# Expert matmuls of a mixture-of-experts layer: plain float32 in place of three float32r products

## The chip, the cores and the metric

## The reference, cut to what matters

Input x is (8, 512, 128). After a layer norm, two branches read the same xn: attention (16 query heads of 8, 8 key/value heads, with a memory term), and a mixture of experts with 8 experts of which each token uses two. Their product is added to x.

```
xn = _layernorm(x)
s  = attention(xn, Wq, Wk, Wv, memory, memory_norm, memory_weight)
logits = einsum('bth,eh->bte', xn, router_w);  top 2, softmax of the two
h1  = gelu(einsum('bth,efh->btef', xn, w1) + b1)      # h = 128, f = 512, e = 8
out = einsum('btef,ehf->bteh', h1, w2) + b2
g   = silu(sum over the two chosen experts of weight * out)
return x + s * g
```

## The kernel before

Tokens lie on 128 partitions in 32 tiles. A front part makes the layer norm, the router, q, k, v and the memory term; some of its matmuls are already plain float32: the query product at L879 (512 columns), the key product at L883 and the memory product at L896 (130 columns for each of four stationary slices of `sigma`). Every token is written twice, once for each of its two experts, into a list sorted by expert (`x_slots`, in HBM). The list is cut into 20 blocks of 512 slots; each half of 256 slots belongs to one expert.

The main part is `unit_loop`, steps 0 to 33. A step st works on several things at once, each engine following its own list written out by hand:

- attention of 32 units of four heads. TensorE writes 16 score tiles of 512 columns (`scores`, L925), from which VectorE takes maxima (L739); it turns the maxima (`turn_maxima`, L988), VectorE splits them in high and low part (L751, L753), SyncE writes them into rows of `q_stack` (L386, `m_hi`, `m_lo`), and in the next step TensorE makes 16 probability tiles (`probabilities`, L913; its first one of a step waits for these rows), ScalarE takes exponentials (L563), TensorE sums them with the values (`sums`, L937, plain float32, 32 stationary columns, four at once). The step after turns the sums back (`output`, L1008) and VectorE divides and adds them into `att` (L769, L771, L777).
- one block of the experts, in steps 4 to 23 (`f_on`), its second part in the step after (`y_on`, steps 5 to 24).

One block takes this way. SyncE loads weights, bias and x rows for the next block (`load_block`, five transfers), into one weight buffer `w_raw`, and waits before it until GpSimd has split the block before (`w_split`). GpSimd splits the weights into `w_hi` (L469) and `w_lo` (L472), both F32R. TensorE turns the x rows (L1072), ScalarE rounds them to `x_hi` (L589), VectorE makes `x_lo` (L787). `hidden(f)`, for each f of four: for each half three products of 256 columns, hi*hi, hi*lo and lo*hi (L953 to L955). ScalarE applies Gelu with the bias b1 (L598), between two table loads (L593, L601). VectorE rounds to `h_hi` (L801) and makes `h_lo` (L804), or GpSimd does for f in `POOL_TILES` (L476). `result(n, f)` accumulates in bank 2, again three products of 256 columns for each half (L971 to L973): y with the model dimension on partitions. ScalarE copies it with the bias b2 (L582), TensorE turns it (L1077) into bank 3, VectorE scales it by the gate (L782), and SyncE stores it to `y_slots` (L357). At the end of a step stand hidden(0), a score, the turn of the maxima, a score, hidden(1), sums, hidden(2), a score, hidden(3), a score, result(0); results 1 to 3 stand at the start of the next step.

After step 24 GpSimd gathers the rows of `y_slots` back with 64 indirect transfers (L487), the second 32 of which add, in the list of steps 25, 27 and 29. ScalarE applies silu at step 31 once all have landed, and the last steps and the output follow.

## Time and profile before

| | |
|---|---|
| median of 3 runs (lowest, highest) | 700.61 us (699.42 to 700.88) |
| span of the profiled execution, first to last instruction | 699.5 us |
| TensorE busy | 621.1 us, 89% (3524 matmul passes) |
| VectorE busy | 552.3 us, 79% |
| ScalarE busy | 476.9 us, 68% |
| GpSimd busy | 385.4 us, 55% |

The profile gives no time of the profiled execution besides its span; the median of the runs lies 1.1 us above that. PE is TensorE, DVE VectorE, ACT ScalarE, POOL GpSimd, SP SyncE (SPq: transfers that it issues). Start times count from the first instruction. The printed duration of a matmul includes the time until its last result is written, so that successive ones overlap.

### The profile page before, as it was taken

To read this page: it belongs to the slowest core of one execution; us is meant where nothing else is said; L and a number is where in the kernel's file an instruction comes from. 1 tells how busy PE (TensorE), PEld (TensorE's weight loads), DVE (VectorE), ACT (ScalarE), POOL (GpSimd) and SP (SyncE) were. 2 spreads that over 40 slices of the span, in tenths; PEclk is the share of its full clock that TensorE was granted. 3 is DMA by queue.
4 is the path that set the end of the run, shared out by engine and by line. 5 is a ranking of instruction groups with operands and counts; after the bars stand their busy time and mean duration, and the time that the engine had idled before them with its cause. 6 is when DMAs were issued, how large, how long until landed. Compare 5 with 4: busy or idle time off the path is not lost.

```text
span 699.5 us, 12292 instructions
## 1 busy us (share of the span) xinstructions
PE 621.1 (89%) x3524; PEld 376.5 (54%) x3524; DVE 552.3 (79%) x1114; ACT 476.9 (68%) x930; POOL 385.4 (55%) x284
## 2 busy tenths in 40 slices
PE   0846589997999999999999999999999999999945
PEld 0723344445666666666666666666666644444412
DVE  5686688765888888888888888888888878888816
ACT  4625316664878788877878887787888756666664
POOL 4427757535355664445566444556654427778840
PEclk9969859998999999999999999999999999999987
DMA  8927642223373133433323333332333012234213
GB/s 245 238 59 217 172 139 69 63 90 100 113 211 92 56 95 101 116 104 97 90 57 94 99 115 104 97 95 63 93 92 116 29 38 77 77 51 60 36 23 120
DMA packets 59371, 70.02 MB, mean 100 GB/s; under 512 B 14528, under 2 KB 43456, under 8 KB 59328
## 3 DMA queue, kind: packets, MB, share of 16 engines
q1 hardware_dynamic: 51648, 61.07, 30.5%
q0 software_dynamic: 7680, 8.43, 5.7%
q8 instruction: 20, 0.33, 0.2%
q14 instruction: 23, 0.19, 0.1%
HBM read 45.28 MB, written 23.67 MB: 99 GB/s over the span
## 4 chain that ended last, share of the span: by engine, by line
PE 57%; DVE 14%; POOL 12%; issue 6%; DMA 5%; SPq 3%; ACT 1%; DVEq 0%; POOLq 0%; ACTq 0%
PE ps L925 13%; PE ps L913 11%; POOL xs L487 11%; PE ps L937 10%; DVE neg_max L739 5%; PE ps L953 3%; PE ps L971 3%; PE ps L972 3%; PE ps L973 3%; PE ps L954 3%; PE ps L955 3%; DMA k_rows<-k_split 2%; DVE att L777 1%; PE ps L1077 1%; PE ps L1072 1%
## 5 line engine op out<-in xcount | busy, mean ns | idle before, releaser
L739 DVE TENSOR_REDUCE neg_max<-ps 128x1 f32<-128x512 f32 x512 | 333.5, 684 | 74.2 <-PE ps L925 73.6
L563 ACT ACTIVATE probs<-ps 128x512 f32<-128x512 f32 x512 | 277.6, 604 | 151.6 <-PE ps L913 150.7
L925 PE MATMUL ps<-k_zero,q_stack 128*128 128x512 f32 x512 | 218.0, 439 | 11.8 <-DVE neg_max L739 9.5
L913 PE MATMUL ps<-q_stack,k_zero 128*128 128x512 f32 x512 | 209.6, 429 | 15.5 <-ACT probs L563 10.3
L476 POOL TENSOR_TENSOR h_lo<-scratch,h_hi 128x512 fp32r<-128x512 f32 x40 | 51.7, 1292 | 175.5 <-DVE h_hi L801 175.5
L913 PEld LDWEIGHTS ps<-q_stack,k_zero 128*128 128x128 f32 x512 | 97.9, 192 | 91.3 <-ACT probs L563 73.1
L925 PEld LDWEIGHTS ps<-k_zero,q_stack 128*128 128x128 f32 x512 | 98.9, 195 | 76.5 <-DVE neg_max L739 60.6
L937 PE MATMUL ps<-probs,v_pair 128*32 128x512 f32 x1024 | 136.9, 607 | 0.7 <-ACT probs L563 0.7
L472 POOL TENSOR_TENSOR w_lo<-scratch,w_hi 128x1024 fp32r<-128x1024 f32 x40 | 95.5, 2387 | 3.1
L487 POOL DMA_INDIRECT xs<-y_slots,slots x64 | 80.1, 1252 | 20.5 <-issue 18.8
L469 POOL TENSOR_TENSOR w_hi<-scratch,consts 128x1024 fp32r<-128x1024 f32 x40 | 76.7, 1918 | 21.5 <-DMA scratch<-x_slots 18.6
L598 ACT ACTIVATE scratch<-ps,bias 128x256 f32<-128x256 f32 x160 | 64.5, 470 | 15.8 <-PE ps L955 13.7
L455 POOL DMA_INDIRECT x_slots<-xn,slots x64 | 62.9, 983 | 19.8 <-issue 18.9
L801 DVE CAST h_hi<-scratch 128x512 fp32r<-128x512 f32 x80 | 47.5, 594 | 0.0
L953 PE MATMUL ps<-x_hi,w_hi 128*128 128x256 f32 x160 | 47.0, 294 | 0.0
L971 PE MATMUL ps<-h_hi,w_hi 128*128 128x256 f32 x160 | 46.7, 292 | 0.0
L972 PE MATMUL ps<-h_lo,w_hi 128*128 128x256 f32 x160 | 45.7, 286 | 0.0
L973 PE MATMUL ps<-h_hi,w_lo 128*128 128x256 f32 x160 | 45.6, 285 | 0.0
L954 PE MATMUL ps<-x_lo,w_hi 128*128 128x256 f32 x160 | 45.0, 281 | 0.0
L955 PE MATMUL ps<-x_hi,w_lo 128*128 128x256 f32 x160 | 44.9, 281 | 0.0
L937 PEld LDWEIGHTS ps<-probs,v_pair 128*32 128x32 f32 x1024 | 20.2, 108 | 42.6 <-issue 31.5
L953 PEld LDWEIGHTS ps<-x_hi,w_hi 128*128 128x128 f32 x160 | 30.1, 188 | 17.7 <-ACT scratch L598 16.8
(113 smaller groups left out, 692.6 us busy)
## 6 DMA issues: line engine op xcount, KB each, us to landing
scratch<-in_w_experts SPq DMA_DIRECT2D x40, 512.0 KB, 3.6
x_slots<-q_stack SPq DMA_DIRECT2D x20, 258.0 KB, 7.4
scratch<-x_slots SPq DMA_DIRECT2D x20, 258.0 KB, 4.5
y_slots<-scratch SPq DMA_DIRECT2D x20, 256.0 KB, 2.2
q_stack<-q_rows SPq DMA_DIRECT2D x128, 36.0 KB
q_rows<-q_split SPq DMA_DIRECT2D x16, 256.0 KB
xs<-in_x SPq DMA_DIRECT2D x8, 256.0 KB, 5.0
k_rows<-k_split SPq DMA_DIRECT2D x16, 128.0 KB
```

The source lines that it names most:

```text
L469: pool.tensor_tensor(w_hi[:, :, w], w_raw[:, :, w], ones[:, 0:1].unsqueeze(2).to_broadcast([P, 2, FF]), ALU.mult).then_inc(w_hi_ready, 1)
L472: pool.tensor_tensor(w_lo[:, :, w], w_raw[:, :, w], w_hi[:, :, w].bitcast(F32), ALU.subtract)\
L487: pool.indirect_dma_start(out=xs[:, t, :], out_offset=None, in_=y_slots, in_offset=bass.IndirectOffsetOnAxis(ap=slots[:, k, t:t + 1], axis=0),
L563: A.activation(probs[:, n % 8, :], ps[:, score_bank(st, n), :], ACT.Exp, scale=SCALE).then_inc(p_ready, 1)
L739: V.tensor_reduce(neg_max[:, st % 2, 4 * j + c:4 * j + c + 1], ps[:, max_bank(st, n), :], AX.X, ALU.max, negate=True).then_inc(max_ready, 1)
L913: T.matmul(ps[:, score_bank(st, n), :], k_zero[:, (st // 2) % 2, j, P * c:P * (c + 1)], q_stack[:, st % 4, :], start=True, stop=True).then ...
L925: T.matmul(ps[:, max_bank(st, n), :], q_stack[:, st % 4, P * c:P * (c + 1)], k_zero[:, (st // 2) % 2, j, :], start=True, stop=True).then_i ...
L937: ins = T.matmul(ps[32 * j:32 * j + 32, 6, :], v_pair[:, (st // 2) % 2, c, VW * j:VW * j + 32], probs[:, 4 * (c % 2) + j, :], start=(c == ...
L953: T.matmul(ps[:, 2 + f % 2, r], w_hi[:, h, w], x_hi[:, r], start=True, stop=False)
L971: T.matmul(ps[:, 2, r], w_hi[:, h, w], h_hi[:, f, r], start=(f == 0 and h == 0), stop=False)
L972: T.matmul(ps[:, 2, r], w_hi[:, h, w], h_lo[:, f, r], start=False, stop=False)
L973: ins = T.matmul(ps[:, 2, r], w_lo[:, h, w], h_hi[:, f, r], start=False, stop=(f == FT - 1 and h == 1))
```

## The change

The expert matmuls read plain float32 operands, and nothing is split any more: `w_hi`, `w_lo`, `x_hi`, `x_lo`, `h_hi`, `h_lo` go, with the instructions of GpSimd, VectorE and ScalarE that make them. The weights get two buffers (`w_even` and `w_odd`), and the wait ahead of a load is for the result of the block before the last, none for block 1. `hidden(f)` has one matmul for each half. `result(n, f)` is turned round: the stationary part is a slice of 128 slots of `h_f32`, the moving part 128 columns of the weights, so that y comes out with the slots on partitions; there is no turn of y, and no copy by ScalarE. Its bias b2 is added by two matmuls with `ones` against `b2_row`, a buffer of zeros whose first row is loaded (one transfer more for each expert). The turns of x write bank 3 in place of 2, and VectorE reads y from bank 2. The diff, cut (buffers, names of semaphores and the host's preparation of arrays left out):

```diff
...
-        w_raw = scratch[:, 0:2048].rearrange("p (h w) -> p h w", h=2)
+        scratch = sb("scratch", [P, 5640])
+        w_even = scratch[:, 0:2048].rearrange("p (h w) -> p h w", h=2)
+        w_odd = sb("w_odd", [P, 2, 2 * FF])
+        w_of = (w_even, w_odd)
...
             def load_block(st, n, experts):
                 for h, e in enumerate(experts):
-                    sp.dma_start(w_raw[:, h], w_experts[bass.ds(e, 1)].rearrange("a p w -> p (a w)"))\
+                    sp.dma_start(w_of[(st - FIRST_BLOCK) % 2][:, h], w_experts[bass.ds(e, 1)].rearrange("a p w -> p (a w)"))\
                       .then_inc(block_in[(st - FIRST_BLOCK) % 2], 16)
                     sp.dma_start(bias[:, (st - FIRST_BLOCK) % 2, h, :],
-                                 b_experts[bass.ds(e, 1)].rearrange("a p w -> p (a w)")).then_inc(block_in[(st - FIRST_BLOCK) % 2], 16)
+                                 b1_experts[bass.ds(e, 1)].rearrange("a p w -> p (a w)")).then_inc(block_in[(st - FIRST_BLOCK) % 2], 16)
+                    sp.dma_start(b2_row[0:1, (st - FIRST_BLOCK) % 2, h, :], b2_experts[bass.ds(e, 1)])\
+                      .then_inc(block_in[(st - FIRST_BLOCK) % 2], 16)
...
                             sp.wait_ge(mem_used, BATCH)
-                        else:
-                            sp.wait_ge(w_split, n * 2)
+                            sp.wait_ge(setup, 5)
+                        elif st > FIRST_BLOCK:
+                            sp.wait_ge(y_psum, n - 1)
                         load_block(st + 1, n, experts)
...
+            pool.memset(b2_row[:], 0.0).then_inc(setup, 1)
...
                                             in_=xn[:, t, :], in_offset=None).then_inc(scattered[k], 16)
 
             def step(st, t, batch, half):
-                if has_block(st - FIRST_BLOCK):
-                    n = t - FIRST_BLOCK
-
-                    pool.wait_ge(block_in[(st - FIRST_BLOCK) % 2], half(2 - FIRST_BLOCK) * BLOCK_IN)
-                    for k, w in enumerate((slice(0, FF), slice(FF, 2 * FF))):
-                        if st > FIRST_BLOCK:
-                            if k == 0:
-                                pool.wait_ge(h_psum, n * FT)
-                            else:
-                                pool.wait_ge(y_psum, n)
-                        pool.tensor_tensor(w_hi[:, :, w], w_raw[:, :, w], ones[:, 0:1].unsqueeze(2).to_broadcast([P, 2, FF]),
-                                           ALU.mult).then_inc(w_hi_ready, 1)
-                        pool.wait_ge(w_hi_ready, n * 2 + (k + 1))
-                        pool.tensor_tensor(w_lo[:, :, w], w_raw[:, :, w], w_hi[:, :, w].bitcast(F32), ALU.subtract)\
-                            .then_inc(w_split, 1)
-                    for f in POOL_TILES:
-                        pool.wait_ge(h_hi_ready, n * 4 + (f + 1))
-                        pool.tensor_tensor(h_lo[:, f, :], h_f32[:, f, :], h_hi[:, f, :].bitcast(F32),
-                                           ALU.subtract).then_inc(h_lo_pool, 1)
-
                 if st % 2 == 0 and has_unit(st + 2):
                     if st >= 2:
...
                         if st - 2 >= 1:
                             act.wait_ge(o_psum, t - 2)
                         A.copy(pv_sb[:], ps[:, 6, :]).then_inc(pv_copied, 1)
-                    if c == 1 and has_block(st - FIRST_BLOCK - 1):
-                        act.wait_ge(y_psum, n)
-                        if st - FIRST_BLOCK - 1 >= 1:
-                            act.wait_ge(yt_psum, n - 1)
-                        for h in range(2):
-                            r = slice(HS * h, HS * (h + 1))
-                            ins = A.activation(y_sb[:, r], ps[:, 2, r], ACT.Identity,
-                                               bias=bias[:, (st - FIRST_BLOCK - 1) % 2, h, FT:FT + 1])
-                        ins.then_inc(y_copied, 1)
                     if c == 2 and has_block(st - FIRST_BLOCK):
                         act.wait_ge(xt_psum, n + 1)
-                        if st > FIRST_BLOCK:
-                            act.wait_ge(y_psum, n)
-                        A.copy(x_hi[:], ps[:, 2, :]).then_inc(x_hi_ready, 1)
+                        A.copy(x_cols[:], ps[:, 3, :]).then_inc(x_cols_ready, 1)
                     if a_on:
                         exps(st - 1, t - 1, c, (2, 3))
                 if has_block(st - FIRST_BLOCK):
                     A.activation(warm[:, 0:1], eps[:], ACT.Gelu)
+                    if st > FIRST_BLOCK:
+                        act.wait_ge(y_psum, n)
                     for f in range(FT):
                         act.wait_ge(h_psum, n * 4 + (f + 1))
                         for h in range(2):
...
                             .rearrange("p t (j r d) -> p t j r d", j=4, r=2)[:, :, :, g % 2, :]
                         V.tensor_tensor(part, part, o_tmp[:], ALU.add).then_inc(att_ready, 1)
                     if c == 2 and has_block(st - FIRST_BLOCK - 1):
-                        dve.wait_ge(yt_psum, n)
+                        dve.wait_ge(y_psum, n)
                         if st - FIRST_BLOCK - 1 >= 1:
                             dve.wait_ge(y_stored, (n - 1) * 16)
-                        V.tensor_tensor(y_rows, ps[:, 3, :].rearrange("p (q d) -> p q d", q=4),
+                        V.tensor_tensor(y_rows, ps[:, 2, :].rearrange("p (q d) -> p q d", q=4),
                                         x_rows[:, (st - FIRST_BLOCK - 1) % 2, :, DM:XW].to_broadcast([P, 4, DM]), ALU.mult)\
                          .then_inc(yt_ready, 1)
-                    if c == 3 and has_block(st - FIRST_BLOCK):
-                        dve.wait_ge(x_hi_ready, n + 1)
-                        V.tensor_tensor(x_lo[:], ps[:, 2, :], x_hi[:].bitcast(F32), ALU.subtract).then_inc(x_lo_ready, 1)
                     if no_block(st):
                         if c < 3 and has_unit(st):
                             maxima(st, t, range(6 + 4 * c, 8 + 4 * c))
...
-                def hidden(f):
-
-                    dve.wait_ge(h_ready, n * 4 + (f + 1))
-                    V.tensor_copy(h_hi[:, f, :], h_f32[:, f, :]).then_inc(h_hi_ready, 1)
-                    if f not in POOL_TILES:
-                        dve.wait_ge(h_hi_ready, n * 4 + (f + 1))
-                        V.tensor_tensor(h_lo[:, f, :], h_f32[:, f, :], h_hi[:, f, :].bitcast(F32),
-                                        ALU.subtract).then_inc(h_lo_ready, 1)
-
...
-                    maxima(st + 1, t + 1, (0, 1))
-                if f_on:
-                    if st > FIRST_BLOCK:
-                        dve.wait_ge(y_psum, n)
-                    hidden(0)
-                    hidden(1)
-                if b_on:
-                    maxima(st + 1, t + 1, (2,))
-                if f_on:
-                    hidden(2)
-                    hidden(3)
-                if b_on:
-                    maxima(st + 1, t + 1, (3,))
+                    maxima(st + 1, t + 1, range(4))
...
                     w = slice(P * f, P * (f + 1))
                     for h in range(2):
                         r = slice(HS * h, HS * (h + 1))
-                        T.matmul(ps[:, 2 + f % 2, r], w_hi[:, h, w], x_hi[:, r], start=True, stop=False)
-                        T.matmul(ps[:, 2 + f % 2, r], w_hi[:, h, w], x_lo[:, r], start=False, stop=False)
-                        ins = T.matmul(ps[:, 2 + f % 2, r], w_lo[:, h, w], x_hi[:, r], start=False, stop=True)
+                        ins = T.matmul(ps[:, 2 + f % 2, r], w_of[(st - FIRST_BLOCK) % 2][:, h, w], x_cols[:, r], start=True, stop=True)
                     ins.then_inc(h_psum, 1)
 
-                def result(n, f):
-
-                    if f in POOL_TILES:
-                        k = len(POOL_TILES)
-                        pe.wait_ge(h_lo_pool, n * k + (POOL_TILES.index(f) + 1))
-                    else:
-                        k = FT - len(POOL_TILES)
-                        pe.wait_ge(h_lo_ready, n * k + (f - sum(g < f for g in POOL_TILES) + 1))
+                def result(n, par, f):
+
+                    pe.wait_ge(h_ready, n * 4 + (f + 1))
                     w = slice(FF + P * f, FF + P * (f + 1))
-
-
-                    for h in range(2):
-                        r = slice(HS * h, HS * (h + 1))
-                        T.matmul(ps[:, 2, r], w_hi[:, h, w], h_hi[:, f, r], start=(f == 0 and h == 0), stop=False)
-                        T.matmul(ps[:, 2, r], w_hi[:, h, w], h_lo[:, f, r], start=False, stop=False)
-                        ins = T.matmul(ps[:, 2, r], w_lo[:, h, w], h_hi[:, f, r], start=False,
-                                       stop=(f == FT - 1 and h == 1))
+                    if f == 0:
+                        for h in range(2):
+                            T.matmul(ps[:, 2, HS * h:HS * (h + 1)], ones, b2_row[:, par, h, :].unsqueeze(1).to_broadcast([P, 2, DM]),
+                                     start=(h == 0), stop=False)
+                    for q in range(4):
+                        r = slice(P * q, P * (q + 1))
+                        ins = T.matmul(ps[:, 2, r], h_f32[:, f, r], w_of[par][:, q // 2, w], start=False,
+                                       stop=(f == FT - 1 and q == 3))
                     if f == FT - 1:
                         ins.then_inc(y_psum, 1)
...
                         pe.wait_ge(block_in[(st - FIRST_BLOCK) % 2], half(2 - FIRST_BLOCK) * BLOCK_IN)
                         if st > FIRST_BLOCK:
-                            pe.wait_ge(y_copied, n)
+                            pe.wait_ge(h_ready, n * 4)
                         for q in range(4):
-                            ins = T.transpose(ps[:, 2, P * q:P * (q + 1)], x_rows[:, (st - FIRST_BLOCK) % 2, q, 0:DM], ident)
+                            ins = T.transpose(ps[:, 3, P * q:P * (q + 1)], x_rows[:, (st - FIRST_BLOCK) % 2, q, 0:DM], ident)
                         ins.then_inc(xt_psum, 1)
-                    if c == 2 and y_on:
-                        pe.wait_ge(y_copied, n)
-                        for q in range(4):
-                            ins = T.transpose(ps[:, 3, P * q:P * (q + 1)], y_sb[:, P * q:P * (q + 1)], ident)
-                        ins.then_inc(yt_psum, 1)
...
                 if f_on:
-                    pe.wait_ge(w_split, n * 2 + 1)
-                    pe.wait_ge(x_lo_ready, n + 1)
+                    pe.wait_ge(x_cols_ready, n + 1)
                     if st > FIRST_BLOCK:
                         pe.wait_ge(yt_ready, n)
                     hidden(0)
...
                 if f_on:
                     pe.wait_ge(h_ready, n * 4 + 3)
-                    pe.wait_ge(w_split, n * 2 + 2)
-                    result(n, 0)
+                    result(n, (st - FIRST_BLOCK) % 2, 0)
...
```

## Rows read from the trace of the kernel before

**Rows 1.** Busy times by stretch: stretch, length, engines (instructions), clock, DMA, GB/s
```profile
300.00:400.00 100.00, 98.55 (x623) 65.71 (x620) 84.07 (x143) 80.32 (x159) 54.17 (x32) 1.00 0.32 95
```

**Rows 2.** TensorE's timeline: start, duration in us, line, operation, tiles, shape, count; turns
```profile
157.01 0.28 PE L988 MATMUL ps<-consts,neg_max 128*16 128x128 f32 x1
...
184.72 0.28 PE L988 MATMUL ps<-consts,neg_max 128*16 128x128 f32 x1
...
551.19 0.28 PE L988 MATMUL ps<-consts,neg_max 128*16 128x128 f32 x1
```

**Rows 3.** Timeline of GpSimd, ahead of the gather
```profile
572.12 0.31 POOL L440 COPY v_pair<-values 128x144 f32<-128x144 f32 x1 [13.35 <-PE ps L937]
```

**Rows 4.** TensorE's timeline: the pause at 167, a step from 299.85, one later place
```profile
167.17 0.79 PE L913 MATMUL ps<-q_stack,k_zero 128*128 128x512 f32 x1 [5.12 <-DMA q_stack<-m_lo]
...
299.85 0.60 PE L1072 MATMUL ps<-consts,scratch 128*128 128x128 f32 x4
300.29 0.60 PE L1077 MATMUL ps<-consts,scratch 128*128 128x128 f32 x4
...
302.74 0.50 PE L913 MATMUL ps<-q_stack,k_zero 128*128 128x512 f32 x1
303.08 0.39 PE L925 MATMUL ps<-k_zero,q_stack 128*128 128x512 f32 x1
...
305.43 0.40 PE L925 MATMUL ps<-k_zero,q_stack 128*128 128x512 f32 x1
305.67 0.28 PE L953 MATMUL ps<-x_hi,w_hi 128*128 128x256 f32 x1
...
306.38 0.40 PE L925 MATMUL ps<-k_zero,q_stack 128*128 128x512 f32 x1
306.74 0.28 PE L988 MATMUL ps<-consts,neg_max 128*16 128x128 f32 x1
...
307.10 0.28 PE L953 MATMUL ps<-x_hi,w_hi 128*128 128x256 f32 x1
...
310.65 0.40 PE L925 MATMUL ps<-k_zero,q_stack 128*128 128x512 f32 x1
311.01 0.35 PE L971 MATMUL ps<-h_hi,w_hi 128*128 128x256 f32 x1
...
319.02 0.50 PE L913 MATMUL ps<-q_stack,k_zero 128*128 128x512 f32 x1
319.62 0.50 PE L925 MATMUL ps<-k_zero,q_stack 128*128 128x512 f32 x1
...
542.78 0.49 PE L913 MATMUL ps<-q_stack,k_zero 128*128 128x512 f32 x1
543.74 0.50 PE L925 MATMUL ps<-k_zero,q_stack 128*128 128x512 f32 x1 [0.46 <-DVE neg_max L739]
```

**Rows 5.** TensorE's timeline in the front part, plain float32
```profile
63.11 0.94 PE L896 MATMUL ps<-memb,scratch 128*128 128x130 f32 x7
63.89 1.02 PE L879 MATMUL ps<-xnT,wqp 128*128 128x512 f32 x2
...
64.32 0.59 PE L879 MATMUL ps<-xnT,wqp 128*128 128x512 f32 x1
```

**Rows 6.** VectorE's timeline: the addition into att
```profile
541.51 1.57 DVE L777 TENSOR_TENSOR att<-att,o_tmp 128x128 f32<-128x128 f32 x1
...
561.91 0.29 DVE L777 TENSOR_TENSOR att<-att,o_tmp 128x128 f32<-128x128 f32 x1
```

**Rows 7.** SyncE's timeline in step 4: issues of transfers
```profile
159.38 0.38 SPq L333 DMA_DIRECT2D scratch<-in_w_experts  x1
...
161.39 0.43 SPq L340 DMA_DIRECT2D scratch<-x_slots  x1
...
162.55 0.54 SPq L386 DMA_DIRECT2D q_stack<-m_lo  x1
```

**Rows 8.** Busy times by stretch, behind the pause (columns as in rows 1)
```profile
167.00:173.30 6.30, 6.13 (x21) 5.45 (x22) 1.56 (x3) 2.86 (x5) 4.08 (x2) 0.50 0.14 34
```

More of the change, by code:

```diff
@@ L123, in max_bank, with build @@
     return n % 4 if u == 0 else n % 2
-def build(nc, x, wq, wk, wv_router, mem_block, mem_weight, w_experts, b_experts, consts_in, out):
+def build(nc, x, wq, wk, wv_router, mem_block, mem_weight, w_experts, b1_experts, b2_experts, consts_in, out):
     ctx = ExitStack()
@@ L187, in build @@
         o_tmp = sb("o_tmp", [P, TPB, 4, DH])
-        scratch = sb("scratch", [P, 6152])
-        w_raw = scratch[:, 0:2048].rearrange("p (h w) -> p h w", h=2)
+        scratch = sb("scratch", [P, 5640])
+        w_even = scratch[:, 0:2048].rearrange("p (h w) -> p h w", h=2)
+        w_odd = sb("w_odd", [P, 2, 2 * FF])
+        w_of = (w_even, w_odd)
         x_rows = scratch[:, 2048:2048 + 2 * 4 * XW].rearrange("p (b q d) -> p b q d", b=2, q=4)
         h_f32 = scratch[:, 3080:3080 + 2048].rearrange("p (b s) -> p b s", b=4)
-        y_sb = scratch[:, 5128:5128 + BS]
-        y_rows = scratch[:, 5640:5640 + BS].rearrange("p (q d) -> p q d", q=4)
-        bias = sb("bias", [P, 2, 2, FT + 1])
-        w_hi = sb("w_hi", [P, 2, 2 * FF], F32R)
-        w_lo = sb("w_lo", [P, 2, 2 * FF], F32R)
-        x_hi = sb("x_hi", [P, BS], F32R)
-        x_lo = sb("x_lo", [P, BS], F32R)
-        h_hi = sb("h_hi", [P, FT, BS], F32R)
-        h_lo = sb("h_lo", [P, FT, BS], F32R)
+        y_rows = scratch[:, 5128:5128 + BS].rearrange("p (q d) -> p q d", q=4)
+        bias = sb("bias", [P, 2, 2, FT])
+        b2_row = sb("b2_row", [P, 2, 2, DM])
+        x_cols = sb("x_cols", [P, BS])
         q_neg, q_exp, q_tanh, sigma = (
@@ L1061, in step @@
                     if c == 0 and y_on:
-                        result(n - 1, 1)
-                        result(n - 1, 2)
+                        result(n - 1, (st - FIRST_BLOCK - 1) % 2, 1)
+                        result(n - 1, (st - FIRST_BLOCK - 1) % 2, 2)
                     if c == 1 and o_on:
@@ L1085, in step @@
                     if c == 0 and y_on:
-                        result(n - 1, 3)
+                        result(n - 1, (st - FIRST_BLOCK - 1) % 2, 3)
                     if a_on and 1 <= c < 3:
@@ L1170 @@
         "w_experts": w_experts,
-        "b_experts": b_experts,
+        "b1_experts": b1_experts,
+        "b2_experts": a["ffn_b2"],
         "consts": consts,
```

16 lines of the change are left out of this document (5 added, 11 removed).

## The prediction

> **What bounds the kernel now.** After the page's busy shares (table above) I read the busy times by stretch [rows 1]: inside the stage that the change touches (steps 4 to 24) TensorE is busy 98.55 of 100 us at a granted clock of 1.00, VectorE 84, ScalarE 80, and GpSimd, which splits the weights, 54. So removing work from GpSimd, VectorE or ScalarE gains nothing by itself; it gains only where TensorE now waits for one of them. The steps are marked by one instruction, the turn of the maxima at L988 [rows 2]: from 184.72 to 551.19 lie 18 steps of 20.36 us each. The step before them is longer, 157.01 to 184.72 = 27.71 us. Behind the stage the end follows it at a fixed distance: GpSimd's last copy of values waits for the last sums of step 24 [rows 3], and the gather of the 64 slot lists starts behind it in GpSimd's order; so what a step gains or loses goes into the time in full.
>
> Inside a step I read TensorE's timeline [rows 4], going by the distance from start to start, since the printed durations overlap. A float32r product of 256 columns takes 0.118 us (six from 305.67 to 306.38), one of 512 columns 0.23 (305.43 to 305.67), a turn of 128 columns 0.11 (four from 299.85 to 300.29). TensorE runs its list nearly without pause, with the following exceptions. (a) 319.02 to 319.62: 0.60, where the like pair at 302.74 to 303.08, also just behind the sums, takes 0.34; so 0.27 is a wait for VectorE's maxima. The last such place, 542.78 to 543.74, has 0.96 - 0.34 = 0.62. (b) 306.38 to 307.10 is 0.72 for a score, the turn and a score, where 0.23 + 0.11 + 0.23 = 0.57 is their own time: 0.15 of waiting. (c) 310.65 to 311.01 is 0.36 where 0.23 is due: 0.13, for the second-to-last Gelu. (d) Once, 5.12 us at 167.17, for the rows of the maxima.
>
> **The change, part by part.** What plain float32 costs on TensorE is shown in the kernel's front part at the same clock [rows 5]. Each such matmul is two passes in the trace: the query product of 512 columns is listed as x2, and its passes start 64.32 - 63.89 = 0.43 us apart. The memory product, 130 columns with a 128-column stationary part that changes each time, takes (63.89 - 63.11) / 7 = 0.112 us a pass. So 256 columns: 0.43 / 2 = 0.215 a pass (an estimate between those two rows); 128 columns: 0.112 (the 130-column row is as good as that shape, its reloads included).
>
> 1. First matmul (hidden): per block 24 float32r products become 8 float32 ones, 16 passes. 16 x 0.215 - 24 x 0.118 = 3.44 - 2.83 = +0.61 us.
> 2. Second matmul (result), turned round: 24 products become 4 (f) x 4 (q) = 16 of 128 columns, 32 passes. 32 x 0.112 - 2.83 = +0.75 us.
> 3. The bias of the second layer, until now free inside ScalarE's copy of y, becomes two matmuls of 256 columns with ones: 4 x 0.215 = +0.86 us.
> 4. The four turns of y go: -0.44 us.
>
> Sum +1.78 us per block, all of it in TensorE's list, times 20 blocks: +35.6 us. Bounds: with passes of 256 columns at the 130-column price scaled, 0.22, it is +37.8; with the 128-column pass at 0.1075 (a quarter of 0.43) +32.7. I keep 35.6.
>
> The Trainium skill speaks against this change: FP8 and Floating Point Precision, section TensorE Precision Notes, says that true float32 takes four passes through the array, against three products here. By that rule a matmul costs four times the float32r product of the same columns; the trace has two listed passes at twice the time, 0.86 for 512 columns against 4 x 0.23 = 0.92. By rule the sum would be some 12 us more (worked out under the rivals).
>
> 5. GpSimd's splitting of weights and hidden values goes, and VectorE's h_hi, h_lo and x_lo. What TensorE gets of it is wait (a). It comes about so: VectorE's addition into att takes 1.57 us while GpSimd runs its tensor operations, and 0.29 when GpSimd has none, 20 us later in the same run [rows 6]; the next maxima queue behind it, and the score waits for them. 1.28 us less is more than the 0.27 to 0.62 that the score waits, so I take the whole wait as gone, 0.5 on average over the 18 steps between these places: -9.0 us. Bounds 0 and -0.6 x 18 = -10.8.
> 6. Waits (b) and (c): the hidden products that stand ahead of the turn and of the result get longer by 0.15 each, VectorE and ScalarE don't, so both waits fill with work: -0.28 x 20 = -5.6 us. Bounds 0 and that.
> 7. Step 4's wait (d). SyncE held the loads of block 1 until GpSimd had split block 0 (159.38), so that they went out just ahead of m_hi and m_lo, which landed behind them, 4.6 us after m_lo's issue at 162.55 [rows 7, 4]. In the changed code the load at step 4 waits for nothing (the other weight buffer is empty), so it leaves some 9 us earlier, and the rows land well before TensorE, which comes later by parts 1 to 3, wants them. -5.1 us. After that pause the granted clock was 0.50 for 6.3 us with TensorE busy 6.13 [rows 8]; without the pause these run in half the time: -3.1. Together -8.2 us, bounds 0 and that. It agrees with the long step: 27.71 - 20.36 = 7.4.
> 8. SyncE issues 7 instead of 5 transfers per block, 0.50 us each (159.38 to 161.39 is four) [rows 7]. For block 0 its x rows end the wait of the first turns in step 4, so +1.0 us once. In later steps x rows are needed most of a step later; m_hi and m_lo stand behind the block's loads in SyncE's list, which is the second rival.
> 9. ScalarE's two copies of y, the x rounding turned into a plain copy, the later y multiplication on another bank: off the path, since TensorE is late with everything these wait for. If that cover is gone (TensorE ahead), ScalarE's y copies would be a gain more, not a cost. The added memset on GpSimd lies in its idle time before the statistics.
>
> Sum on the profiled execution's span of 699.5 us: +35.6 - 9.0 - 5.6 - 8.2 + 1.0 = +13.8, so 713.3. The median of the runs, 700.61, lies 1.1 above the span; I add that: 714.4 us. A step should take 20.36 + 1.78 - 0.5 - 0.28 = 21.36 us.
>
> **The rivals.** (A) The waits don't go: other waits (a Gelu that the next hidden product needs, the exponentials behind the table load) take their place. Speaks for it: the order of TensorE's list is fixed, and any late operand stops it. Against: every engine but TensorE gets work taken away. Price: parts 5 and 6 back, +14.6: 729 us.
> (B) The rows of the maxima come late in every step. From the turn at 306.74 to the end of result(0), 311.01 + 0.71, lie 5.0 us now; changed, three longer hidden products, the bias and the result less the waits make about 6.2. Against that stand two issues (1.2, as from 161.39 to 162.55 [rows 7]), the casts ahead of them (some 0.5, my estimate), and a landing that took 4.6 when the loads were just ahead: 6.3. If SyncE's loads move back by their two added issues, it is late by about 1 us in 18 steps: +18, 732 us. It decides from the point where the loads end behind the turn; the y store that they follow comes earlier by the four turns and wait (a), which speaks against.
> (C) Faster: the extra 0.1 us at each change between the sums and other products (0.34 against 0.23 behind the sums [rows 4], and as much ahead of them) is not TensorE's own but a wait for exponentials and maxima. Then the relieved engines would remove it too: about 1.1 us a step over eight places, 22 us in all, and the time is 714.4 - 22 = 692. It ends on the other side once it is worth more than 0.7 us a step. Against: the gap is there at every such place that I looked at, whatever ScalarE and VectorE are doing then.
> (D) A float32 matmul costs four float32r products of its columns: hidden 8 x 4 x 0.118 - 2.83 = +0.94, result 16 x 4 x 0.059 - 2.83 = +0.94, bias +0.94, less 0.44: 2.38 a block, 12 us more: 726. The rows of the front part [rows 5] speak against. The page of the Trainium skill named above, FP8 and Floating Point Precision, section TensorE Precision Notes, says this.
> (E) Step 4 keeps its wait, for another transfer: +8.2, 723 us.
>
> **How the numbers follow.** Forecast 714.4: 0.60, with 706 to 721 as its own range. (A) 0.15, (B) 0.08, (C) 0.04, (D) 0.04, (E) 0.07; 0.02 for a result within 0.2% of before, about what a measurement of this kernel can tell from no change. Leaving out (C), the smallest-priced part below 706 and most of (B), the range is 706 to 729. Slower by over 0.2%: 0.94; the same 0.02; faster 0.04, case (C).
>
> **What would show it.** The distance of the turns at L988 near 21.4 us; hidden passes 0.215 and result passes 0.112 apart; the att addition at 0.3 us in all steps; no pause and no half clock at the first block; TensorE busy in the stage still above 98%. I am wrong if the distance stays at 20.4 (then TensorE's list was not the bound, or float32 costs less), or if pauses on m_lo appear in each step.

## The result, and the profile after

The changed kernel takes 715.32 us (median of 4 runs, 713.24 to 715.80), the kernel before 700.18 beside it: ratio 1.0214, 95% interval 1.0196 to 1.0232. It is slower by 15 us; the forecast was 714.4. A second set of runs gave 714.19 us, ratio 1.0176 (1.0155 to 1.0197). The profiled execution took 714.88 us with a span of 712.7.

The page of the changed kernel, busy times of the engines in us:

```profile
PE 645.8 (91%) x3524; PEld 396.2 (56%) x3524; DVE 456.1 (64%) x974; ACT 463.0 (65%) x890; POOL 164.3 (23%) x165
```

VectorE lost 96 us of work and GpSimd 221, and the kernel is slower: only TensorE, 25 us busier, counts. Busy times by stretch of the changed kernel (columns as in rows 1):

```profile
300.00:400.00 100.00, 100.00 (x584) 66.87 (x581) 57.87 (x103) 73.50 (x142) 0.62 (x2) 1.00 0.32 94
```

Against [rows 1] TensorE went from 98.55 to 100.00 of 100 us, with 584 listed passes where there were 623. TensorE's timeline of the changed kernel: the three turns that answer to [rows 2], the place of the old pause, and parts of a step (L857 and L869 scores, L897 hidden, L906 bias, L910 result, L925 the turn of the maxima):

```profile
158.83 0.27 PE L925 MATMUL ps<-consts,neg_max 128*16 128x128 f32 x1
...
164.29 1.05 PE L910 MATMUL ps<-scratch 128*128 128x128 f32 x8
165.10 0.47 PE L857 MATMUL ps<-q_stack,k_zero 128*128 128x512 f32 x1
...
180.06 0.27 PE L925 MATMUL ps<-consts,neg_max 128*16 128x128 f32 x1
...
289.83 1.03 PE L897 MATMUL ps<-x_cols,scratch 128*128 128x256 f32 x4
290.50 0.58 PE L869 MATMUL ps<-k_zero,q_stack 128*128 128x512 f32 x1
290.92 1.02 PE L906 MATMUL ps<-b_row,consts 128*128 128x256 f32 x4
291.78 1.05 PE L910 MATMUL ps<-scratch 128*128 128x128 f32 x8
...
292.91 0.40 PE L869 MATMUL ps<-k_zero,q_stack 128*128 128x512 f32 x1
...
300.19 0.50 PE L857 MATMUL ps<-q_stack,k_zero 128*128 128x512 f32 x1
300.52 0.39 PE L869 MATMUL ps<-k_zero,q_stack 128*128 128x512 f32 x1
...
306.52 1.03 PE L897 MATMUL ps<-x_cols,w_odd 128*128 128x256 f32 x4
307.20 0.58 PE L869 MATMUL ps<-k_zero,q_stack 128*128 128x512 f32 x1
307.62 0.27 PE L925 MATMUL ps<-consts,neg_max 128*16 128x128 f32 x1
307.65 0.48 PE L869 MATMUL ps<-k_zero,q_stack 128*128 128x512 f32 x1
307.96 1.02 PE L897 MATMUL ps<-x_cols,w_odd 128*128 128x256 f32 x4
...
562.79 0.27 PE L925 MATMUL ps<-consts,neg_max 128*16 128x128 f32 x1
```

A pass that follows a plain float32 one is listed with a start that lies within it, so sums are read over a whole run of passes. The bias: 291.78 - 290.92 = 0.86 for four passes of 256 columns, 0.215 each. Result: 292.91 - 291.78 = 1.13 for eight passes of 128 columns and a score of 0.23, so 0.112 a pass. Hidden: 307.96 - 306.52 = 1.44 for four passes (0.86), a score, the turn and a score (0.57), so nothing is left of wait (b). Behind the sums 300.52 - 300.19 = 0.33, wait (a) is gone. Wait (c) would now stand ahead of the bias; the bias starts 290.92 - 289.83 = 1.09 behind hidden(3), which is four passes (0.86) and a score (0.23), so it is gone too. From the turn of step 4 to that of step 5 no row has a wait: the pause of [rows 4] is gone, and with it the stretch at half clock. Busy times by stretch of the changed kernel in that step:

```profile
160.00:185.00 25.00, 25.00 (x146) 16.85 (x146) 14.06 (x26) 18.05 (x38) 0.31 (x1) 1.00 0.30 87
```

The span in four parts, by the turns:

| stretch | before | after | change | forecast |
|---|---|---|---|---|
| start to the turn of step 4 | 157.01 | 158.83 | +1.8 | +1.0 (part 8) |
| step 4 | 27.71 | 21.23 | -6.5 | -6.7 (1.78 - 0.28 - 8.2) |
| 18 steps | 366.47 | 382.73 | +16.3 | +18.0 (18 x 1.0) |
| the rest | 148.31 | 149.91 | +1.6 | +1.5 (one block) |

A step takes 382.73 / 18 = 21.26 us, forecast 21.36. The other rows that answer to those of before, from the timelines of VectorE, GpSimd and SyncE:

```profile
554.19 0.29 DVE L745 TENSOR_TENSOR att<-att,o_tmp 128x128 f32<-128x128 f32 x1
```

```profile
585.60 0.31 POOL L437 COPY v_pair<-values 128x144 f32<-128x144 f32 x1 [41.24 <-PE ps L881]
```

```profile
153.70 0.38 SPq L326 DMA_DIRECT2D w_odd<-in_w_experts  x1
...
160.41 0.53 SPq L382 DMA_DIRECT2D q_stack<-m_lo  x1
...
304.73 0.37 SPq L326 DMA_DIRECT2D scratch<-in_w_experts  x1
...
307.77 0.38 SPq L335 DMA_DIRECT2D scratch<-x_slots  x1
308.64 0.60 SPq L382 DMA_DIRECT2D q_stack<-m_hi  x1
```

The addition into att takes 0.29 us in a step where [rows 6] had 1.57. GpSimd's last copy still waits for the last sums [rows 3], 13.5 us later. In step 4 the loads go out at 153.70, 5.7 us earlier than in [rows 7]. In a steady step they are through 0.5 us ahead of m_hi (308.15 against 308.64).

### The profile page after: what moved, and what is told of

The parts are those of the page before. It is cut to its first block, busy times and chain, and to the rows that moved or that the text cites. A ratio compares the mean times of both kernels' runs of the same rounds, so it can differ in the third digit from the quotient of the medians.

```text
span 712.7 us, 11943 instructions
## 1 busy us (share of the span) xinstructions
PE 645.8 (91%) x3524; PEld 396.2 (56%) x3524; DVE 456.1 (64%) x974; ACT 463.0 (65%) x890; POOL 164.3 (23%) x165
## 4 chain that ended last, share of the span: by engine, by line
PE 69%; POOL 11%; DVE 7%; DMA 4%; issue 4%; SPq 3%; ACT 2%; POOLq 0%; DVEq 0%; ACTq 0%
PE ps L857 15%; PE ps L881 14%; PE ps L869 13%; POOL xs L464 11%; PE ps L897 10%; PE ps L910 10%; PE ps L906 2%; DVE neg_max L707 2%; DMA k_rows<-k_split 2%; PE ps L945 2%; PE ps L1009 1%; PE ps L813 1%; DMA xs<-y_slots,slots 1%; DMA xs<-in_x 1%; SPq L296 1%
## 5 line engine op out<-in xcount | busy, mean ns | idle before, releaser
L869 PE MATMUL ps<-k_zero,q_stack 128*128 128x512 f32 x512 | 222.6, 451 | 6.1 <-DVE neg_max L707 3.4
L857 PE MATMUL ps<-q_stack,k_zero 128*128 128x512 f32 x512 | 214.1, 438 | 9.9 <-ACT probs L540 9.6
L857 PEld LDWEIGHTS ps<-q_stack,k_zero 128*128 128x128 f32 x512 | 97.8, 192 | 88.5 <-ACT probs L540 75.4
L869 PEld LDWEIGHTS ps<-k_zero,q_stack 128*128 128x128 f32 x512 | 98.1, 193 | 66.2 <-DVE neg_max L707 48.3
L437 POOL COPY v_pair<-values 128x144 f32<-128x144 f32 (+1 forms) x16 | 5.5, 346 | 455.9 <-PE ps L881 447.5
L897 PE MATMUL ps<-x_cols,w_odd 128*128 128x256 f32 x160 | 42.1, 386 | 0.0
L897 PE MATMUL ps<-x_cols,scratch 128*128 128x256 f32 x160 | 42.1, 386 | 0.0
L910 PEld LDWEIGHTS ps<-scratch 128*128 128x128 f32 x320 | 40.4, 192 | 2.2
L910 PEld LDWEIGHTS ps<-w_odd,scratch 128*128 128x128 f32 x320 | 40.4, 192 | 2.2
L910 PE MATMUL ps<-scratch 128*128 128x128 f32 x320 | 40.5, 275 | 0.0
L910 PE MATMUL ps<-w_odd,scratch 128*128 128x128 f32 x320 | 40.5, 275 | 0.0
L897 PEld LDWEIGHTS ps<-x_cols,w_odd 128*128 128x128 f32 x160 | 29.6, 190 | 12.5 <-ACT scratch L566 8.4
L897 PEld LDWEIGHTS ps<-x_cols,scratch 128*128 128x128 f32 x160 | 29.6, 190 | 12.5 <-ACT scratch L566 8.4
```

Of the source, the lines that this page charges most:

```text
L857: T.matmul(ps[:, score_bank(st, n), :], k_zero[:, (st // 2) % 2, j, P * c:P * (c + 1)], q_stack[:, st % 4, :], start=True, stop=True).then ...
L869: T.matmul(ps[:, max_bank(st, n), :], q_stack[:, st % 4, P * c:P * (c + 1)], k_zero[:, (st // 2) % 2, j, :], start=True, stop=True).then_i ...
L897: ins = T.matmul(ps[:, 2 + f % 2, r], w_of[(st - FIRST_BLOCK) % 2][:, h, w], x_cols[:, r], start=True, stop=True)
L910: ins = T.matmul(ps[:, 2, r], h_f32[:, f, r], w_of[par][:, q // 2, w], start=False, stop=(f == FT - 1 and q == 3))
```

## The experiments

### Undoing parts of the change

**The result not turned round**: plain float32 and two weight buffers as in the change, but the result in its old orientation, the bias inside ScalarE's copy, y turned back.

```diff
+                            ins = A.activation(y_sb[:, r], ps[:, 2, r], ACT.Identity,
+                                               bias=bias[:, (st - FIRST_BLOCK - 1) % 2, h, FT:FT + 1])
...
-                    if f == 0:
-                        for h in range(2):
-                            T.matmul(ps[:, 2, HS * h:HS * (h + 1)], ones, b2_row[:, par, h, :].unsqueeze(1).to_broadcast([P, 2, DM]),
-                                     start=(h == 0), stop=False)
-                    for q in range(4):
-                        r = slice(P * q, P * (q + 1))
-                        ins = T.matmul(ps[:, 2, r], h_f32[:, f, r], w_of[par][:, q // 2, w], start=False,
-                                       stop=(f == FT - 1 and q == 3))
+                    for h in range(2):
+                        r = slice(HS * h, HS * (h + 1))
+                        ins = T.matmul(ps[:, 2, r], w_of[par][:, h, w], h_f32[:, f, r], start=(f == 0 and h == 0),
+                                       stop=(f == FT - 1 and h == 1))
...
+                        for q in range(4):
+                            ins = T.transpose(ps[:, 3, P * q:P * (q + 1)], y_sb[:, P * q:P * (q + 1)], ident)
```

> The changed kernel, with the turning round of the second matmul undone, still on plain float32: 8 matmuls of 256 columns for each block instead of 16 of 128, y with the model dimension on partitions, the bias inside ScalarE's copy, and the four turns of y back. If TensorE's list sets the step, a block costs 16 x 0.215 - 32 x 0.111 = -0.11 us for the products, -0.86 for the bias and +0.44 for the turns, in all -0.53 us: a step of about 20.7 and a span of about 702. If the chain copy, turn, multiplication puts a wait into the list, the step stays at 21 or above and the span at 710 or above.

Measured: 699.74 us, ratio 0.9972 (0.9953 to 0.9990). Turns of the maxima, TensorE's timeline:

```profile
179.18 0.27 PE L926 MATMUL ps<-consts,neg_max 128*16 128x128 f32 x1
...
550.08 0.27 PE L926 MATMUL ps<-consts,neg_max 128*16 128x128 f32 x1
```

370.90 / 18 = 20.61 us a step, 0.66 less than in the changed kernel. By the prediction's prices turning round costs 0.14 for the result, 0.86 for the bias and gives 0.44 for the turns: 0.56. So plain float32 without the turning round is worth a little (0.3%), and that not in the steady steps: these are 0.25 us longer than before (20.36), and what makes up for it is step 4, which fell from 27.71 to 179.18 - 158.59 = 20.59 us (the turn ahead of it stands at 158.59). What makes the change slower is the result turned round, and of that the bias.

**The bias on VectorE**: b2 loaded to all partitions, added by VectorE as it reads y, no bias matmuls.

```diff
-                    sp.dma_start(b2_row[0:1, (st - FIRST_BLOCK) % 2, h, :], b2_experts[bass.ds(e, 1)])\
+                    sp.dma_start(b2_row[:, (st - FIRST_BLOCK) % 2, h, :],
+                                 b2_experts[bass.ds(e, 1)].partition_broadcast(P).rearrange("p a d -> p (a d)"))\
...
+                        V.tensor_tensor(y_rows.rearrange("p (h q) d -> p h q d", h=2),
+                                        ps[:, 2, :].rearrange("p (h q d) -> p h q d", h=2, q=2), b2, ALU.add).then_inc(y_chain, 1)
+                        dve.wait_ge(y_chain, n)
...
-                    if f == 0:
-                        for h in range(2):
-                            T.matmul(ps[:, 2, HS * h:HS * (h + 1)], ones, b2_row[:, par, h, :].unsqueeze(1).to_broadcast([P, 2, DM]),
-                                     start=(h == 0), stop=False)
```

> The changed kernel, with one part undone: the two bias matmuls go, and VectorE adds the bias (loaded to all partitions) to y ahead of the gate, one operation of about 0.7 us more in a step. If TensorE's list sets the step, each block loses 4 passes of 0.215 = 0.86 us, a step falls from 21.26 to about 20.4 and the span by 17 us to about 695.5, a little below the kernel before. If VectorE's longer list or the larger bias transfers take over as the bound, the span stays above 703.

Measured: 715.30 us, ratio 1.0216 (1.0184 to 1.0249): no gain, a clear miss. The passes are gone, but waits that the changed kernel doesn't have are there. TensorE's and SyncE's timelines of one step:

```profile
309.81 0.27 PE L924 MATMUL ps<-consts,neg_max 128*16 128x128 f32 x1
...
316.42 0.49 PE L860 MATMUL ps<-q_stack,k_zero 128*128 128x512 f32 x1 [0.96 <-DMA q_stack<-m_lo]
```

```profile
307.68 0.37 SPq L326 DMA_DIRECT2D scratch<-in_w_experts  x1
...
310.82 0.38 SPq L336 DMA_DIRECT2D scratch<-x_slots  x1
311.24 0.63 SPq L382 DMA_DIRECT2D q_stack<-m_hi  x1
311.93 0.54 SPq L382 DMA_DIRECT2D q_stack<-m_lo  x1
```

The y store now waits for one VectorE operation more, and the loads, which follow it in SyncE's order, begin 2.13 us ahead of the turn of the maxima (307.68 and 309.81), where the changed kernel has 2.89 (304.73 and 307.62). So they end (311.20) 1.4 us behind the turn, the rows go out right behind them, and TensorE, which waits for these, starts 4.5 us after m_lo's issue (311.93 to 316.42). This is rival (B). The point named for it, loads that end behind the turn, does not decide, though: in the changed kernel they end 0.5 us behind it as well (308.15 and 307.62), without a wait. There m_hi goes out 1.0 us behind the turn (308.64), here 1.4 (311.24); the larger part is the landing, which in the steady steps of the changed kernel takes 1.8 to 3.2 us from m_lo's issue.

**The same, with the rows of the maxima ahead of the loads in every step**, to tell that reading from another (VectorE's added work holds the step):

```diff
-                if no_block(st):
-                    maxima_rows()
-                    block()
-                else:
-                    block()
-                    maxima_rows()
+                maxima_rows()
+                block()
```

> The changed kernel with the bias added by VectorE, as in the earlier version, and with the rows of the maxima issued ahead of the block's loads in every step. Theory (the bias passes are on the path, and what they gave back was eaten by TensorE waiting for the rows behind the larger loads): steps without waits, 21.27 - 0.86 = 20.4 us each, so 18 x 0.87 less than 713.6, some 697 us, and no idle time of TensorE ended by the rows of the maxima. Rival (the rows are late for another reason, or VectorE's added work is what holds the step): steps stay at 21.3 us and the time at 715.

Measured: 699.55 us, ratio 0.9981 (0.9962 to 1.0001). The turns stand at 181.02 and 548.52, 367.50 / 18 = 20.42 us a step, 0.84 less than in the changed kernel: the four bias passes (0.86). TensorE doesn't wait for the rows any more. The same edit that was worth nothing is worth 15 us with the rows issued first. The rows first without the bias edit were not tried on the changed kernel; its steady steps have no wait for the rows that this could remove.

**Step 4's load held back again**, in the changed kernel, until two hidden tiles of block 0 are done:

```diff
                         elif st > FIRST_BLOCK:
                             sp.wait_ge(y_psum, n - 1)
+                        else:
+                            sp.wait_ge(h_psum, 2)
```

> The changed kernel, with SyncE's loads of block 1 in step 4 held until the second hidden product is done, about as late as in the kernel before. If the pause at the first block came from the rows of the maxima standing behind these loads, it comes back, about 4 us long since TensorE arrives later now, and perhaps a stretch at half clock behind it: +4 to +8 us, a span of 717 to 721. If the pause went for another reason (TensorE simply arriving later), the span stays at 711 to 714.

Measured: 716.61 us, ratio 1.0215 (1.0198 to 1.0233). The pause is back in its old place. Timelines of TensorE and SyncE, step 4:

```profile
167.77 0.50 PE L859 MATMUL ps<-q_stack,k_zero 128*128 128x512 f32 x1 [1.88 <-DMA q_stack<-m_lo]
```

```profile
160.93 0.37 SPq L326 DMA_DIRECT2D w_odd<-in_w_experts  x1
...
164.93 0.53 SPq L384 DMA_DIRECT2D q_stack<-m_lo  x1
```

The step grew by 2.1 us, less than expected: the rows landed 2.8 us after the issue of m_lo, not 4.6 as in [rows 4, 7]. Place and cause of part 7 hold; the 5.12 us belong to the old timing.

**GpSimd kept busy** in the changed kernel with splits that nobody reads (a multiplication d_hi, a subtraction d_lo of two SBUF tensors, twice a block).

```diff
+                        pool.tensor_tensor(d_hi[:], src, ones[:, 0:1].unsqueeze(2).to_broadcast([P, 2, FF]),
+                                           ALU.mult).then_inc(d_chain, 1)
+                        pool.wait_ge(d_chain, n * 2 + (k + 1))
+                        pool.tensor_tensor(d_lo[:], src, d_hi[:].bitcast(F32), ALU.subtract).then_inc(d_done, 1)
```

> The changed kernel, with GpSimd kept busy: in each step it does the four tensor operations that split the weights before, on idle data and into buffers that nobody reads. If the wait of the score for the maxima went because GpSimd no longer holds up VectorE's addition, the addition is at 1.1 to 1.6 us again and the wait comes back in part or in full: +0.2 to +0.5 us a step, a span of 717 to 722. If the wait went because TensorE comes later in its longer list, the addition gets slow again but the span stays at 711 to 714.

Measured: 715.69 us, ratio 1.0201 (1.0184 to 1.0218), and the addition kept to 0.29 to 0.34 us. This refutes "any work of GpSimd slows it", not the collision: in every step the addition came in the last 0.02 to 0.20 us of d_hi. The two engines' timelines, of a step in which it came 0.18 us before the end of d_hi (171.51):

```profile
171.33 0.33 DVE L764 TENSOR_TENSOR att<-att,o_tmp 128x128 f32<-128x128 f32 x1
```

```profile
169.62 1.89 POOL L470 TENSOR_TENSOR d_hi<-xs,consts 128x1024 fp32r<-128x1024 f32 x1 [1.88 <-PE ps L929]
```

**The same, with the second multiplication halved**, so that the subtraction runs when VectorE begins the addition:

```diff
+                        hs = slice(0, 2 - k)
-                        pool.tensor_tensor(d_hi[:], src, ones[:, 0:1].unsqueeze(2).to_broadcast([P, 2, FF]),
+                        pool.tensor_tensor(d_hi[:, hs], src[:, hs], ones[:, 0:1].unsqueeze(2).to_broadcast([P, 2 - k, FF]),
```

> The changed kernel with GpSimd computing splits that nobody reads, as in the earlier version, but with the second pair's first operation cut to half, so that the subtraction of two SBUF tensors is running when VectorE begins the attention addition. Theory (the addition, two SBUF operands, is held to the end of GpSimd's subtraction, and this is what TensorE waited for in the kernel before): the addition takes 1.2 to 1.8 us in the steady steps and ends within 0.2 us of the subtraction's end; the scores wait for the maxima by some 0.5 us a step, and the time is 9 us longer, 724 us. Rival (the addition's length is not GpSimd's doing): it stays at 0.3 us and the time at 715. Between them: the addition is held, but TensorE's list has no wait, since its own passes have grown: 715 to 717 us.

Measured: 734.38 us, ratio 1.0499 (1.0471 to 1.0527). VectorE, GpSimd and TensorE in one step:

```profile
303.06 1.82 DVE L765 TENSOR_TENSOR att<-att,o_tmp 128x128 f32 x1 [0.16 <-DVE o_tmp L759]
```

```profile
302.35 2.39 POOL L474 TENSOR_TENSOR d_lo<-xs,d_hi 128x1024 fp32r<-128x1024 f32 x1
```

```profile
304.20 0.49 PE L877 MATMUL ps<-q_stack,k_zero 128*128 128x512 f32 x1
305.54 0.50 PE L889 MATMUL ps<-k_zero,q_stack 128*128 128x512 f32 x1 [0.84 <-DVE neg_max L727]
```

The addition begins inside the subtraction and ends 0.14 us after it (304.88 against 304.74); the maxima follow, and the score starts 1.34 us after its neighbour instead of 0.33. Each steady step is 1.0 us longer, (580.14 - 178.91) / 18 = 22.29, so that the time grew by 19 us, twice what was expected. This is the whole chain of part 5, put back by hand. The kernel before fits it: the addition of [rows 6] ended at 543.08, and GpSimd's w_lo, which it met, at 542.94 (540.55 and 2.39 long in its timeline). In each of the 18 steady steps there it ended 0.14 or 0.15 us behind the end of a w_lo.

### Doing parts of it to the kernel before

**The product kept in PSUM**, so that the addition has one SBUF operand less; GpSimd splits as before.

```diff
-                        V.tensor_tensor(o_tmp[:], o[:, :, :, 0:DH], rden[:].unsqueeze(3).to_broadcast([P, TPB, 4, DH]),
+                        V.tensor_tensor(o[:, :, :, 0:DH], o[:, :, :, 0:DH], rden[:].unsqueeze(3).to_broadcast([P, TPB, 4, DH]),
...
-                        V.tensor_tensor(part, part, o_tmp[:], ALU.add).then_inc(att_ready, 1)
+                        V.tensor_tensor(part, part, o[:, :, :, 0:DH], ALU.add).then_inc(att_ready, 1)
```

> The kernel before, with one thing changed: VectorE's product o_tmp is written in place into the PSUM bank instead of SBUF, so that the addition into att has one SBUF operand instead of two. GpSimd goes on splitting. If the score waits because VectorE's addition is held up by GpSimd's work, the addition falls from 1.1 to 1.6 us to about 0.3, the wait of 0.27 to 0.7 us at each of 18 steps goes, a step falls from 20.36 to about 19.8 and the span by 9 to 10 us to about 690. If TensorE's waits only move on to another place, the span stays at 699 to 700.

Measured: 689.66 us, ratio 0.9844 (0.9814 to 0.9874). The addition in VectorE's timeline, and GpSimd's beside it:

```profile
316.14 0.29 DVE L777 TENSOR_TENSOR att<-att,ps 128x128 f32 x1 [0.19 <-DVE ps L771]
```

```profile
314.92 2.40 POOL L472 TENSOR_TENSOR w_lo<-scratch,w_hi 128x1024 fp32r<-128x1024 f32 x1
```

The addition runs wholly inside w_lo and takes 0.29 us. The turns stand at 186.33 and 541.89, so a step falls from 20.36 to 355.56 / 18 = 19.75: wait (a) was worth 0.61 a step.

The Trainium skill, SBUF — State Buffer, section "SBUF: two separate sides", says that VectorE and GpSimd share a port pair as an exclusive lock, taken against a GpSimd operation that reads SBUF also by a VectorE operation with two SBUF inputs; the one that comes second blocks. The traces agree in each case: held until 0.14 us past the end of d_lo (1.82 us), until 0.15 us past the end of d_hi (0.33 us, 171.66 against 171.51), and not held with one input in PSUM (0.29 us).

**The rows of the maxima ahead of the loads in step 4 alone**:

```diff
-                if no_block(st):
+                if no_block(st) or st == FIRST_BLOCK:
                     maxima_rows()
                     block()
```

> The kernel before, with one thing changed: in step 4 alone SyncE writes the rows of the maxima ahead of the loads of block 1. If the pause of 5.12 us at the first block comes from the rows landing behind these loads, the pause goes, with it the stretch at half clock that cost about 3.1 us, and the span falls by 8 us to about 691.5; the long step (27.7 us) becomes about 20. If the pause only moves (block 1 now comes too late for its turns in step 5), the span stays at 699 to 700.

Measured: 697.91 us, ratio 0.9967 (0.9947 to 0.9987). Step 4 fell by 8.0 us to 19.70, as part 7 priced it, but half came back one step later. TensorE and SyncE:

```profile
185.09 0.50 PE L913 MATMUL ps<-q_stack,k_zero 128*128 128x512 f32 x1 [2.91 <-DMA q_stack<-m_lo]
```

```profile
177.72 0.38 SPq L333 DMA_DIRECT2D scratch<-in_w_experts  x1
...
180.86 0.54 SPq L386 DMA_DIRECT2D q_stack<-m_lo  x1
```

The wait moved to step 5, where the loads, held by GpSimd's split (its last w_lo ended at 177.54), again stood ahead of the rows.

**Both, and then both with the rows first in every step** (the order edit shown above):

> The kernel before with both edits: the rows of the maxima first in step 4, and the product in place in PSUM. If both waits are what the change gave back, and they add up, the span falls by 17 to 18 us to about 682, below both kernels, with three float32r products left as they are. If they overlap or move, it is no better than the better one of the two alone.

> The kernel before with the attention product written in place in PSUM, and with the rows of the maxima issued ahead of the block's loads in every step, not in the first block's alone. Theory (the wait for the rows is a matter of SyncE's order only, and moved one step on because the loads of the second block were still ahead of the rows): the step of 24.44 us and the one of 20.39 that the last version still had fall to its 19.7, so 686.5 - 4.7 - 0.7 = 681 us of span, some 682 us. Rival (the block's loads, now 2.5 to 3.5 us later, are late themselves: the split of the weights on GpSimd or the turn of the x rows waits for them): a step of 20.5 us or more and 700 us or more. If the pause only moves on again, 687.

Measured: both 687.15 us, ratio 0.9809 (0.9766 to 0.9853), with the pause still in step 5; with all steps in order 682.37 us, ratio 0.9745 (0.9716 to 0.9774), faster than either kernel. TensorE's timeline of the latter:

```profile
314.96 0.40 PE L921 MATMUL ps<-k_zero,q_stack 128*128 128x512 f32 x1
315.32 0.28 PE L984 MATMUL ps<-consts,neg_max 128*16 128x128 f32 x1
315.35 0.48 PE L921 MATMUL ps<-k_zero,q_stack 128*128 128x512 f32 x1
315.68 0.28 PE L949 MATMUL ps<-x_hi,w_hi 128*128 128x256 f32 x1
...
319.22 0.40 PE L921 MATMUL ps<-k_zero,q_stack 128*128 128x512 f32 x1
319.56 0.36 PE L967 MATMUL ps<-h_hi,w_hi 128*128 128x256 f32 x1
```

The turns at 177.33 and 532.16 make 354.83 / 18 = 19.71 us a step, with (b) and (c) still in it: 315.68 - 314.96 = 0.72 for 0.57, and 319.56 - 319.22 = 0.34 for 0.23. Wait (c) is missing in six of the 18 steps, here as in the kernel before, so that the two take 0.15 + 0.07 = 0.22 on average. Taking these off (19.49), the products alone cost 21.26 - 19.49 = 1.77 us a block more in the changed kernel, where the prediction had 1.78.

**The changed kernel once more**, beside the second group of runs: the 714.19 us given at the start.

> The changed kernel once more, beside the other three on the same chip: a span of 711 to 714 and a step of 21.26 us. It shows how far the front part, 2.0 us later in the changed kernel's profile than in that of before, moves from run to run.

## Why the prediction held, and where it didn't

- Parts 1 to 4 (passes): hidden 0.215, bias 0.215, result 0.112 a pass, as taken from the front part; 1.77 against 1.78 a block. Rival (D) falls with it. Its rule, four passes for true float32 (the Trainium skill, FP8 and Floating Point Precision, section TensorE Precision Notes), would make the bias's 512 columns 4 x 0.23 = 0.92 us; the trace has 0.86, so the rule is near but here the row decides.
- Part 5: right in cause, shown by the late subtraction in one direction and the product in PSUM in the other. Its size was too small: 0.5 forecast, 0.61 with the product in PSUM. The wait itself was read well: over the 18 steps of the kernel before, the score starts 0.87 us behind its neighbour on average, in the last version above 0.34, so it waited 0.54. What the prediction left out is the score's successor, which loses 0.10 behind a wait: 319.96 - 319.62 = 0.34 where 303.31 - 303.08 = 0.23. TensorE's timeline of the kernel before, behind the pairs of [rows 4]:

```profile
303.31 0.40 PE L913 MATMUL ps<-q_stack,k_zero 128*128 128x512 f32 x1
...
319.96 0.39 PE L913 MATMUL ps<-q_stack,k_zero 128*128 128x512 f32 x1
```

  Together 0.64 in place of 0.5, less 0.06 for waits (b) and (c) (part 6): this is nearly all of the 0.1 us a step, 1.7 us in all, by which the 18 steps came out below the forecast.
- Part 6: both waits filled. Their size was read from one step, 0.28; as (c) is missing in six of the 18, they are 0.22 on average. Rival (A) didn't occur: no row of TensorE's list has a wait in the steady steps.
- Part 7: -6.5 for the step against -6.7. Its cause is shown by the held load (pause back) and by the rows moved ahead (-8.0 in that step). The loads left 5.7 us earlier, 7.5 counted from the turn of the step, where it said some 9; that was enough. Rival (E) didn't occur.
- Part 8 failed: "+1.0 us once" for block 0's x rows. Counted from the fourth turn of the maxima (141.31, before 139.29) these rows were issued 0.97 us later, as forecast, but the first turns, which wait for them, started 3.99 us after their issue (152.30), where it had been 5.18 (150.50). So they waited 0.25 us against 0.46, and from the fourth turn to that of step 4 the kernel lost nothing: 17.52 us against 17.72. Why the rows landed sooner stays open. That the first stretch grew by 1.8 us all the same has another origin: 2.0 us arose before the fourth turn, in code that the change doesn't touch but for a memset. The changed kernel run once more has this turn at 141.90, its variants above have it from 139.03 to 141.89, and the kernel before and its variants from 139.29 to 141.57. That points to the spread of the front part from execution to execution, which the prediction didn't allow for; with one profile of most versions it is not shown to be all of it.
- Part 9: nothing of it shows in the time; GpSimd and VectorE have 221 and 96 us less to do, and no row of a steady step waits for ScalarE's copy or for y.
- The last term, 1.1 us beyond the span, set a median against the span of another execution. The profiled execution of the changed kernel shows 714.88 - 712.7 = 2.2, and later runs of the kernel before show 1.8 to 3.4.
- That the time came within 1 us of the forecast is in part luck. Without the 2.0 us of the front part the span grew by 11.2 us where 13.8 was forecast: 1.7 less in the 18 steps and 1.2 less at block 0's x rows, with 0.2 more in step 4 and 0.1 in the rest. The front part and the 1.1 us more beyond the span made up for it.
- Rival (B) didn't occur in the changed kernel, where the loads end 0.5 us ahead of m_hi, although they end behind the turn, the point from which it was to decide. It lay near all the same: the bias on VectorE walks straight into it. Rival (C) is refuted: 0.33 stays behind the sums with VectorE at 58 of 100 and ScalarE at 73.5.

## What to carry to other kernels

In a stage where one engine is busy 98%, count what each edit puts into that engine's list, pass by pass: taking 317 us of work off two other engines here gave back only the waits that they caused. Those waits were to be had for less: an operand of VectorE left in PSUM and two small transfers issued ahead of five others brought 18 us, where the change lost 15. And before an edit is called worthless, look for a wait that has taken its place: the bias on VectorE was worth 0 or 15 us by the order of SyncE's issues.

## Not expected of the hardware

- Small transfers that are issued right behind large ones land late by amounts that matter: the two rows of maxima landed 1.7 us after the second issue where they were issued first (nearly every steady step of the last version), 1.8 to 3.2 in the changed kernel, 3.4 to 5.0 in steps 5 to 22 with the larger b2 loads just ahead. Right behind the loads of a single step it was 2.8 (held load), 4.2 (rows first in step 4 alone, step 5) and 4.6 (kernel before, step 4); why it varies so stays open.
- A pause cost more than its length. Behind 2.91 us of waiting (rows first in step 4 alone) the granted clock was 0.63 and then 0.85, so for part of that time at the lower of its two levels, 1.2 GHz (0.50), and that step took 24.25 us where the kernel before had 20.16. Behind the 1.88 us of the held load it stayed at 1.00, 2.4 GHz, from 166 to 178 us. Busy times by stretch of the former (columns as in rows 1):

```profile
185.00:188.00 3.00, 2.91 (x13) 2.72 (x14) 0.69 (x1) 1.64 (x3) 2.86 (x2) 0.63 0.60 173
188.00:192.00 4.00, 4.00 (x23) 3.44 (x21) 2.14 (x4) 2.23 (x5) 2.68 (x2) 0.85 1.06 298
```
